# Blocks and gather groups of a sparse two-layer sum: 13 blocks beside ten gather groups, and a gap in the row finishing

### What is the reference?

```python
def spmm(h):
    return jax.ops.segment_sum(adj_val[:, None] * h[adj_col], adj_row, num_segments=N)
h = E
acc = E
for _ in range(LAYERS):          # 2
    h = _l2norm(spmm(h))
    acc = acc + h
graph_item_embs = acc / (LAYERS + 1)
hidden = graph_item_embs[items]
seq_hidden = jnp.take_along_axis(hidden, alias_inputs[..., None], axis=1)
...                              # attention over the 50 items of a session
scores = (W_K * _l2norm(sess_emb)) @ _l2norm(graph_item_embs).T
```

### What was edited?

A slot has ten gathered groups instead of twelve, the last slot four instead of eight. A layer has 13 blocks instead of 11, so that 144 groups of a layer are gathered instead of 152 (1,147 gathers instead of 1,211), and 13 instead of 11 slots hold the 49 steps of a block. The 49 steps are dealt anew over the ten groups. A block covers seven tiles of rows, finished in units of four and three tiles: 28 units a layer instead of 25. Beside the blocks a table says in which group a step of the finishing runs on which engine, so that one group lies between a step and the VectorE or ScalarE step that reads it (ScalarE in group 1, VectorE in group 2, and so on); before, they were in the same group or the next one. In the last slot the finishing is packed into four groups, and the rest follows the last group. GpSimd's index buffer has five places instead of four, and the session indices are computed in groups 1 to 5 of a slot.

```diff
-    MG, BG, LG = 12, 4, 8
+    MG, BG, LG = 10, 4, 4
     SG = MG + BG
     NBK = (NG - MG - LG) // SG
     NSLOT = NBK + 2
     NPG = NG - BG * NBK
-    UT = 4
+    IR = 5
     RW = 96
-    BLK_T = 2 * UT * P
+    ST = 7
+    BLK_T = ST * P
...
-    PARTS = [[5, 5, 3, 5, 3, 5, 3, 5, 3, 4, 4, 4], [5] + [4] * 11]
+    PARTS = [[6, 6, 3, 6, 4, 6, 3, 6, 3, 6], [5] * 9 + [4]]
...
+    DVE_PARTS = [[(0, 0), (2, 1)], [(0, 0), (2, 1), (4, 2)]]
+    PE_PARTS = [[(0, 0)], [(0, 0), (5, 1)]]
+    ACT_PARTS = [[(1, 0)], [(1, 0), (6, 2), (3, 1)]]
...
-            if is_last(m):
-                starts = [(2 * (m - 2), 1), (2 * (m - 2) + 1, 2), (U0, 3), (U1, 4)]
-            else:
-                starts = [(2 * (m - 2), 5), (2 * (m - 2) + 1, 8)]
-            return [(u, k - at) for u, at in starts if 0 <= k - at < (2 if layer == 0 else 4)]
+            if not is_last(m):
+                return []
+            starts = [(m - 2, 0, 0), (m - 2, 1, 1), (NV - 1, 0, 2)]
+            return [(v, h, k - at) for v, h, at in starts if 0 <= k - at < (2 if layer == 0 else 4)]
+
+        def units_beside(m, k, table):
+
+            if not has_finish(m) or is_last(m):
+                return []
+            return [(m - 2, h, part) for h, at in ((0, 0), (1, 3)) for group, part in table if k == at + group]
+
+        def ends(m, k, layer, first, second):
+
+            if not (is_last(m) and k == LG - 1):
+                return []
+            return [(NV - 2 + u // 2, u % 2, part) for u, part in (first if layer == 0 else second)]
...
-            for g in range(4):
+            for g in range(IR):
                 stage_indices(g, g)
```

More of the change, by code:

```diff
@@ L63, in build, with unit @@
     NPG = NG - BG * NBK
-    UT = 4
+    IR = 5
     RW = 96
-    BLK_T = 2 * UT * P
+    ST = 7
+    BLK_T = ST * P
     LATE = 2
[L68 to L79, removed]
+    NV = NT // ST
+    NU = NV * 2
+    assert NG == NBK * SG + MG + LG and SG * EG * N // NNZ == BLK_T and NV * ST == NT and NV == NBK + 1
+    assert MG % IR == 0 and MG % 2 == 0 and LG % 2 == 0 and NPG // MG * MG + LG == NPG
+    def unit(v, h):
+        return v * ST + 4 * h, 4 - h
     CB = NT // 2
@@ L98, in build @@
     IDX_C = L // IDX_L
-    EARLY_T = 3
-    assert EARLY_T + NSLOT == T and 2 * IDX_C + 2 == MG and IDX_C < LG
+    EARLY_T = 2
+    assert EARLY_T + NSLOT - 1 == T and IDX_C == 5 and MG == 10
     SC = 500
@@ L225, in build @@
         idx_l = sb("idx_l", [P, 2, IDX_L])
-        idx_slot = sb("idx_slot", [P, 4, TG], U32)
+        idx_slot = sb("idx_slot", [P, IR, TG], U32)
         edge_slot = sb("edge_slot", [P, 2, 2 * TG])
@@ L234, in build @@
         ident_b = sb("ident_b", [P, CB + 1], BF16)
-        block_at = sb("block_at", [1, NBK], I32)
-        block_n = sb("block_n", [1, NBK], I32)
+        block_at, block_n = (part_of_stage(NBK).bitcast(I32)[0:1, :] for _ in range(2))
         iota = qT
@@ L369, in dve_parts @@
+        def units_beside(m, k, table):
[6 more added lines that the diff above has]
+            return [(NV - 2 + u // 2, u % 2, part) for u, part in (first if layer == 0 else second)]
         def dve_parts(m, k, layer):
             on = finishing(m, k, layer)
-            parts = [(u, 1) for u, d in on if d == 1] + [(u, 0) for u, d in on if d == 0]
@@ L372, in dve_parts @@
[L372 to L375, removed]
+            return units_beside(m, k, DVE_PARTS[layer]) + [(v, h, 1) for v, h, d in on if d == 1] + [(v, h, 0) for v, h, d in on if d == 0] + \
+                [(v, h, 2) for v, h, d in on if d == 2] + \
+                ends(m, k, layer, [(3, 0), (3, 1)], [(3, 0), (2, 2), (3, 1), (3, 2)])
         def pe_parts(m, k, layer):
@@ L378, in pe_parts @@
             on = finishing(m, k, layer)
[L379 to L382, removed]
+            return units_beside(m, k, PE_PARTS[layer]) + [(v, h, 0) for v, h, d in on if d == 0] + [(v, h, 1) for v, h, d in on if d == 2] + \
+                ends(m, k, layer, [(3, 0)], [(3, 0), (2, 1), (3, 1)])
         def act_parts(m, k, layer):
@@ L385, in act_parts @@
             on = finishing(m, k, layer)
[L386 to L392, removed]
-            if layer == 1:
[L395 to L398, removed]
+            return units_beside(m, k, ACT_PARTS[layer]) + [(v, h, 0) for v, h, d in on if d == 1] + [(v, h, 2) for v, h, d in on if d == 3] + \
+                [(v, h, 1) for v, h, d in on if d == 2] + \
+                ends(m, k, layer, [(3, 0)], [(1, 2), (3, 0), (2, 1), (2, 2), (3, 1), (3, 2)])
@@ new lines, in loads_in, with items_in @@
+        def loads_in(m, k, layer):
+            if layer == 1:
+                return [m + EARLY_T] if k == 0 and not is_last(m) else []
+            return [0 if k == 0 else 1] if isinstance(m, int) and m == NBK and k in (0, 5) else []
+        def items_in(m, k, layer):
+            if layer == 1:
+                return (m + EARLY_T, [k - 1]) if 1 <= k <= IDX_C and not is_last(m) else (0, [])
+            if isinstance(m, int) and m == NBK and k not in (0, 5):
+                c = (k - 1) % 5
+                return k // 5, [c] if c < 3 else [3, 4]
+            return 0, []
@@ L412, in finish_late @@
             with eng.If_lt(ordered, one):
[L413 to L418, removed]
+                with eng.Fori(0, NV) as v:
+                    for h in range(2):
+                        for part in range(parts):
+                            finish(v, h, part)
         def session_steps(step, eng):
@@ L489, in _, with store_h1, store_graph @@
             sp.dma_start(base_rows[0:LAST_T, NT - 1, :], E[(NT - 1) * P:N, :]).then_inc(s_base, 16)
-            def store_h1(u):
-                t0, w = unit(u)
-                sp.wait_ge(s_rows, u + 1)
+            def store_h1(v, h):
+                t0, w = unit(v, h)
+                sp.wait_ge(s_rows, v * 2 + h + 1)
                 sp.dma_start(h1_v[:, t0:t0 + w, :], h1_rows[:, t0:t0 + w, :]).then_inc(s_h1, 16)
-            def store_graph(u):
-                t0, w = unit(u)
-                sp.wait_ge(s_rows, NU + u + 1)
+            def store_graph(v, h):
+                t0, w = unit(v, h)
+                sp.wait_ge(s_rows, NU + v * 2 + h + 1)
                 for k in range(COPIES):
@@ L502, in _ @@
             for u in range(NU):
-                store_h1(u)
+                store_h1(u // 2, u % 2)
             for u in range(NU):
-                store_graph(u)
+                store_graph(u // 2, u % 2)
             def store_tile(u):
@@ L536, in _ @@
             pool.wait_ge(s_const, 4)
-            nc.gpsimd.iota(onehot_b[:, NBK * SG + MG:NG].bitcast(I32), [[0, LG]], base=LAST[2][0] * P,
+            nc.gpsimd.iota(onehot_b[:, NBK * SG + MG:NG].bitcast(I32), [[0, LG]], base=(NT - 3) * P,
                            channel_multiplier=0, allow_small_or_imprecise_dtypes=True).then_inc(s_const, 1)
@@ L554, in _, with gather @@
                     pool.wait_ge(s_h1, 16 * NU)
-                def gather(g, i, four, tiles):
-                    slot = four % 2
+                def gather(g, q, tiles):
                     pool.wait_ge(s_gidx, g + (layer * NPG + 1))
@@ L563, in gather @@
                         nc.gpsimd.indirect_dma_start(
[L564 to L572, removed]
+                            out=gath[:, q % 2, j, :], out_offset=None, in_=src,
+                            in_offset=bass.IndirectOffsetOnAxis(
+                                ap=idx_slot[:, (q + layer * NPG) % IR, j:j + 1], axis=0),
+                        ).then_inc(s_gath[q % 2][j], 16)
+                with pool.Fori(0, NPG // MG) as i:
+                    for q in range(MG):
+                        gather(i * MG + q, q, TG)
+                for q in range(LG):
+                    gather(NPG - LG + q, q, TG if q < LG - 1 else TAIL_T)
             pool.wait_ge(s_gr, 16 * NU * COPIES)
@@ L657, in stage_ahead @@
                     act.wait_ge(s_group, n + 3)
[L658 to L661, removed]
+                    at = (k + layer * NPG) % IR
+                    before_last = isinstance(m, int) and m == NSLOT - 2
+                    if is_last(m) or (before_last and k + IR - MG >= LG):
+                        if layer == 0:
+                            stage_indices(k + IR - LG if is_last(m) else k + IR - MG - LG, at)
+                    else:
+                        stage_indices(group_of(m, k + IR), at)
                     if not is_last(m) or k + 2 < LG:
@@ L665, in stage_ahead, with finish @@
                         stage_edges(k + 2 - LG, k % 2)
-                def finish(u, part):
+                def finish(v, h, part):
+                    u = v * 2 + h
                     n = u + layer * NU
-                    t0, w = unit(u)
+                    t0, w = unit(v, h)
                     if part == 0:
@@ L697, in finish_now @@
                     with act.If_eq(ordered, one):
-                        for u, part in parts:
-                            finish(u, part)
+                        for v, h, part in parts:
```

(25 more changed lines are left out.)

### What did one profiled run look like?

One profiled execution on the slowest core, in us unless ns is written; L12 is line 12 of the kernel. 1 busy time (PEld: TensorE's weight loads), 2 busy tenths in 40 slices (PEclk: granted clock), 3 DMA queues, 4 the chain that ended last, 5 costly groups with the idle time before them and its releaser, 6 DMA issues.

```text
span 4347.7 us, 70387 instructions
## 1 busy us (share of the span) xinstructions
PE 3602.4 (83%) x16503; PEld 2356.5 (54%) x16504; DVE 2338.6 (54%) x6972; ACT 2486.8 (57%) x6408; POOL 3135.2 (72%) x3238
## 2 busy tenths in 40 slices
PE   4788889898888835888888888888747999999998
PEld 4566666666666534565566656566523444444443
DVE  5555566655555643455554455554534555555553
ACT  2355556555556421566656666656534777777775
POOL 6777777777777767777777777677757777777770
PEclk6799999989999855989888898888857999999999
DMA  4112221121222221122222222222221444444444
GB/s 124 52 53 59 58 58 56 55 58 56 58 58 59 59 57 54 54 73 61 70 59 70 71 69 61 69 60 70 72 80 51 146 149 155 153 148 148 152 148 161
DMA packets 214756, 360.93 MB, mean 83 GB/s; under 512 B 68040, under 2 KB 145873, under 8 KB 214394
## 3 DMA queue, kind: packets, MB, share of 16 engines
q0 software_dynamic: 103104, 211.36, 17.4%
q1 hardware_dynamic: 99978, 143.62, 9.3%
q10 hardware_dynamic: 11312, 2.61, 0.3%
HBM read 222.16 MB, written 135.20 MB: 82 GB/s over the span
## 4 chain that ended last, share of the span: by engine, by line
PE 40%; issue 17%; POOL 15%; DVE 15%; ACT 7%; DMA 3%; DVEq 2%; ACTq 0%; POOLq 0%; SPq 0%
POOL work L563 12%; PE bank L1483 10%; PE bank L1529 7%; PE bank L1520 5%; PE bank L1637 5%; DVE onehot L926 4%; PE bank L1674 3%; POOL work L588 3%; PE bank L1651 3%; PE bank L1659 2%; DMA work<-in_L_rec_E_dram,idx_slot 2%; ACT stage L704 2%; DVE stage L1130 1%; PE bank L1511 1%; PE bank L1681 1%
## 5 line engine op out<-in xcount | busy, mean ns | idle before, releaser
L563 POOL DMA_INDIRECT work<-h_rows,idx_slot x1211 | 1170.1, 966 | 450.2 <-issue 356.3
L563 POOL DMA_INDIRECT work<-in_L_rec_E_dram,idx_slot x1211 | 1185.1, 979 | 382.3 <-issue 347.1
L1483 PE MATMUL bank<-onehot,work 128*128 128x96 f32 x4844 | 763.3, 313 | 262.9 <-DVE onehot L926 118.9
L588 POOL DMA_INDIRECT work<-graph_rows,sess_idx x800 | 777.4, 972 | 278.8 <-issue 228.5
L752 ACT ACTIVATE stage<-stage 128x288 f32<-128x288 f32 x1078 | 575.3, 534 | 612.2 <-PE bank L1529 516.0
L1529 PE MATMUL bank<-stage 128*128 128x288 f32 x2156 | 827.0, 469 | 91.4 <-ACT stage L704 58.7
L1483 PEld LDWEIGHTS bank<-onehot,work 128*128 128x128 f32 x4844 | 693.6, 221 | 364.2 <-DVE onehot L926 108.1
L1520 PE MATMUL bank<-seq,stage 128*128 128x128 f32 x4312 | 849.3, 325 | 0.0
L1520 PEld LDWEIGHTS bank<-seq,stage 128*128 128x128 f32 x4312 | 635.4, 211 | 83.0
L926 DVE TENSOR_SCALAR onehot<-qT,edge_slot 128x96 f32<-128x96 f32 x2422 | 671.0, 347 | 0.1
L1130 DVE TENSOR_TENSOR stage<-bank,two_lanes 128x256 f32<-128x256 f32 x1078 | 451.8, 420 | 270.9 <-PE bank L1511 233.3
(11 more groups left out here) (206 smaller groups left out, 3689.4 us busy)
## 6 DMA issues: line engine op xcount, KB each, us to landing
out_dram<-seq SPq DMA_DIRECT2D x128, 750.0 KB, 3.5
graph_rows<-seq SPq DMA_DIRECT2D x92, 256.0 KB
work<-in_L_rec_E_dram,idx_slot POOLq DMA_INDIRECT x1211, 2.5
work<-h_rows,idx_slot POOLq DMA_INDIRECT x1211, 2.5
work<-graph_rows,sess_idx POOLq DMA_INDIRECT x800, 2.6
seq<-in_L_rec_E_dram SPq DMA_DIRECT2D x24, 256.0 KB
h_rows<-seq SPq DMA_DIRECT2D x23, 256.0 KB, 2.3
out_dram<-seq SPq DMA_DIRECT2D x16, 250.0 KB, 2.4
```

Source lines behind the costliest of these rows:

```text
L563: nc.gpsimd.indirect_dma_start(out=gath[:, slot, j, :], out_offset=None, in_=src, in_offset=bass.IndirectOffsetOnAxis(ap=idx_slot[:, four, ...
L588: nc.gpsimd.indirect_dma_start(out=ring[:, c % RING, i, :], out_offset=None, in_=graph_dram, in_offset=bass.IndirectOffsetOnAxis(ap=sess_i ...
L1483: last = nc.tensor.matmul(bank[0][:, 0:RW], gath[:, slot, j, :], onehot[:, j, 0:RW], start=(j == 0), stop=(j == tiles - 1))
```

### What were the times without the change?

| | before |
|---|---|
| median of 3 runs | 4345.7 us (4345.07 to 4346.28) |
| the profiled execution's own time | 4349.54 us |
| its span | 4347.7 us |
| PE busy (TensorE matmul) | 3602.4 us, 83% |
| PEld busy (weight load) | 2356.5 us, 54% |
| DVE busy (VectorE) | 2338.6 us, 54% |
| ACT busy (ScalarE) | 2486.8 us, 57% |
| POOL busy (GpSimd) | 3135.2 us, 72% |
| gathers of layer 0 and of layer 1 (L563) | 1211 each |
| chain that ended last | PE 40%, issue 17%, POOL 15%, DVE 15%, ACT 7% |

### Did it help?

New time over old: 1.0139, so slower.

The changed kernel takes 4406.3 us (4401.9 to 4412.5), beside 4346.0 us of the kernel before: a ratio of 1.0139, with a 95% interval from 1.0121 to 1.0156. It is 60 us slower. The profiled execution has a span of 4406.4 us, 58.7 more than before.

A forecast was written before the change was run, and what follows sets the result against it. With GpSimd needing only 100 us, TensorE and its partners set the slot: 13 x (109 + 110.5) against 11 x (123.1 + 130.3) adds 67 us, and 100 saved outside the blocks gives -33 us: 4315 us, range 4255 to 4400.

The forecast's parts named there:

- the limit moves from GpSimd to TensorE: Block slots: ten groups need 100 us of GpSimd, so TensorE with its partners sets the slot.
- TensorE's own work in a slot: Layer 0 slot: TensorE's 108 us lose two groups of 16 matmul records, 4.4 us, leaving 104 us.
- what remains beside that work: TensorE's idle time: some 6 us stay in layer 0, about half goes in layer 1; slots 109 and 110.5 us.
- half of its 21 us removed by the gap in layer 1: Layer 1 slots: the gap removes about half of TensorE's 21 us of idle time.
- the stretches outside the blocks: Six groups a layer go, 120 us in all; 20 given back for the packed finishing, so 100 us saved.
- The row that the prediction had for it: Layer 1: VectorE, held by the finishing's norms, makes TensorE wait; 56.8 us in 1,000 us.
- such a rise from the gap: TensorE's clock in layer 1: from 0.87 nearer to layer 0's 0.93, counted as 3 us a slot.
- The other side: Clock unchanged, ScalarE's root steps hold TensorE as before: slots 112 and 115.5 us, about 4420 us; slower had chance 0.35.

### Why was the prediction wrong?

The main cause of the loss is the number of blocks. A slot, the 49 steps of one block beside its gathered groups, became shorter, 112.75 us in layer 0 and 115.5 in layer 1 instead of 122.8 and 129.5, but a layer has 13 of them instead of 11. 13 x 228.2 us against 11 x 252.3 are 192 us more, and what lies outside the blocks gave back only 133. With the gap in the finishing (one group between a step of it and the engine that reads the step) in both, 13 blocks beside ten groups take 4406 us and 11 blocks beside twelve groups 4281: by the ratios to the kernel before (1.0139 and 0.9842) the two more blocks of each layer cost 3.0%, about 129 us. What the change brings with the blocks (units of four and three tiles, 49 steps dealt over ten groups, five places for indices, a packed last slot) was not measured apart from their number. The gap is a gain. Alone, with the finishing of a slot also started five groups earlier, it makes the kernel 70 us faster; without the gap, but with the earlier start, the 13 blocks take 4461 us. The change put a gain of 50 to 70 us and a loss of 110 to 130 us together.

**Right: the limit moves from GpSimd to TensorE.** The prediction held that GpSimd sets the slots of layer 0 before, and that ten groups would leave it time to spare. Before, a slot of layer 0 took 122.8 us and GpSimd needed about 121 of them; after, the slot takes 112.75 us, GpSimd needs 102, and its wait for VectorE to free a buffer went from 2 to 10.9 us a slot. TensorE is busy for 101.9 of the 112.75 us. With 46 instead of 49 steps in each block the kernel took 112 us less, 3.3 us a slot in layer 0 and 6.5 in layer 1, so the steps of the block do set the slot, in layer 0 with some slack.

**Right: TensorE's own work in a slot.** It was put at 104 us in layer 0; in layer 1 the prediction's terms (109 us, less 4.4 for two gathered groups and 3 for a better clock) give about 102. Measured are 101.9 and 100.2.

**Wrong: what remains beside that work.** This is the step that failed. Slots of 109 and 110.5 us were expected, with some 6 us of TensorE's idle time left in layer 0, and half of its 21 us removed by the gap in layer 1. Measured are 112.75 and 115.5 us: TensorE idles 10.9 us a slot in layer 0 (14.5 before) and 15.2 in layer 1 (20.9 before). Part of the miss is the sum itself: 102 us of work and half of 21 us of idle time are about 112 us for layer 1, not 110.5, which is some 21 us of the total. The 8.7 us of the two slots together, 13 times, are 113 us. The whole error is 92 us (59 more instead of 33 less): the stretches outside the blocks took 33 us off it, since they gave 133 us instead of 100, and 12 came from reading the two slots before as 253.4 us instead of 252.3.

**Where the idle time stayed.** The waits did not go, they changed places. Here are groups of TensorE in the kernel before, ten whole slots of layer 0 and then ten of layer 1 (busy us, mean ns, idle us just before them, and what ended it):

```profile
L1483 PE MATMUL bank<-onehot,work 128*128 128x96 f32 x1920 | 263.3, 284 | 76.0 <-DMA work<-in_L_rec_E_dram,idx_slot 42.2 <-DVE onehot L926 15.9 <-issue 14.5
L1511 PE MATMUL bank<-stage,ident_b 49*128 49x128 bf16 x490 | 113.4, 235 | 24.7 <-DVE stage L1130 24.1
...
L1529 PE MATMUL bank<-stage 128*128 128x288 f32 x980 | 385.9, 480 | 54.8 <-ACT stage L704 39.9
L1511 PE MATMUL bank<-stage,ident_b 49*128 49x128 bf16 x490 | 114.9, 238 | 76.8 <-DVE stage L1130 76.8
L1500 PE MATMUL bank<-ident,stage 128*128 128x128 f32 x80 | 17.7, 360 | 44.9 <-DVE stage L1255 44.9
```

And in the changed kernel, twelve slots of each layer, where L1483, L1511 and L1529 are L1497, L1526 and L1544:

```profile
L1497 PE MATMUL bank<-onehot,work 128*128 128x96 f32 x1921 | 244.2, 281 | 31.2 <-issue 17.5 <-DVE onehot L940 13.6
L1526 PE MATMUL bank<-stage,ident_b 49*128 49x128 bf16 x588 | 134.5, 232 | 48.3 <-DVE stage L1144 48.3
...
L1544 PE MATMUL bank<-stage 128*128 128x288 f32 x1176 | 474.9, 491 | 101.0 <-ACT stage L719 84.0
L1526 PE MATMUL bank<-stage,ident_b 49*128 49x128 bf16 x588 | 138.6, 239 | 66.1 <-DVE stage L1144 62.6 <-ACT stage L719 3.5
```

In layer 0 the idle time ahead of the gathered matmuls fell from 7.6 to 2.6 us a slot, as the prediction had it. But the idle time ahead of the matmul that spreads a step's column numbers (L1511, L1526), nearly all of it waiting for VectorE, rose from 2.5 to 4.0 us, and the idle time ahead of the closing matmul of a step from 3.2 to 4.1 us (32.2 us in the ten slots, 49.3 in the twelve). In layer 1 the wait for the second norm (L1500, 4.5 us a slot) is gone, and the idle time ahead of L1511 fell from 7.7 to 5.5 us. But the idle time ahead of the closing matmul, most of it waiting for ScalarE, rose from 5.5 to 8.4 us. The gap itself has a part in that: with 13 blocks the wait for ScalarE there is 84.0 us in twelve slots with the gap and 30.5 without it. In all the gap removed 3.2 us of layer 1's idle time a slot beside 13 blocks, and 3.6 beside 11, and not half of 21. The row that the prediction had for it, 56.8 us of waiting for VectorE in 1,000 us, is 7.4 us a slot and so less than the half.

**ScalarE's part.** The gap took away what it was made for: VectorE's waits for the two norms of layer 1, 125 us in ten slots before, are 0 after. But it moved no work off ScalarE. Each root of the finishing makes ScalarE load a function table for it and another to go back. So it stands in the changed kernel (times of ScalarE in layer 1: start, duration, line, operation):

```profile
2215.60 0.27 ACT L689 ACTIVATE hsT<-bank 128x128 f32<-128x128 f32 x1
...
2216.51 0.23 ACT L689 ACTIVATION_READ_ACCUMULATOR stage<-bank 128x1 f32 x1
2216.76 1.28 ACT L694 ACT_TABLE_LOAD   x1
2218.05 0.21 ACT L694 ACTIVATE row_h_norm<-row_h_sq 128x4 f32<-128x4 f32 x1
2218.28 1.28 ACT L766 ACT_TABLE_LOAD   x1
2219.57 0.53 ACT L766 ACTIVATE stage<-stage 128x288 f32<-128x288 f32 x1
```

From the first square of the unit at 2215.60 us to the next row weight at 2219.57 ScalarE does nothing for the block for 4 us, and the steps of a block follow each other in 1.3 to 1.6 us. A gap of one group lets VectorE work on, but TensorE needs ScalarE in every step. With a copy in place of the roots, so that no table is loaded, the same 13-block kernel took 4259 us instead of 4406, 147 us less. Most of it is in layer 1, where the slot is 9.7 us shorter; in layer 0 it is 1.7 us shorter, so most of the idle time of layer 0 has other causes. The Trainium skill, in the section "What ACT_TABLE_LOAD costs" of "ScalarE: Activation LUTs", gives a load 1283 ns and a drain of about 1380 ns with it. The load agrees (1.28 us here); of a drain these lines show nothing, since the load starts 0.02 us after the read before it and the root follows it at once.

**The change of slots.** At the changes of blocks TensorE waits for VectorE. In this one of layer 1 the block before has ended, TensorE works off one gathered group and the first two matmuls of the new block, and the next step starts after a wait of 3.65 us (TensorE of the changed kernel; in brackets the idle time and what ended it):

```profile
2189.55 2.02 PE L1497 MATMUL bank<-onehot,work 128*128 128x96 f32 x16 [1.19 <-issue]
2191.50 0.28 PE L1526 MATMUL bank<-stage,ident_b 49*128 49x128 bf16 x2
2195.43 0.28 PE L1526 MATMUL bank<-stage,ident_b 49*128 49x128 bf16 x1 [3.65 <-DVE stage L1144]
2195.65 1.22 PE L1535 MATMUL bank<-seq,stage 128*128 128x128 f32 x4
...
2201.51 0.71 PE L1535 MATMUL bank<-seq,stage 128*128 128x128 f32 x4
```

The chain of work that ended last goes through VectorE here, at the head of the loop over the slots (L417; DVEq is VectorE's sequencer, "issue" is time in which it waits for nothing that the profile shows):

```profile
2189.69 0.06 DVEq L417
2189.75 3.53 issue
2193.28 0.09 DVEq L417
```

At the 10 changes of layer 0 and the 11 of layer 1 where the loop jumps back, about 5.5 to 6 us pass on VectorE from the addition that ends the block to the addition of the next gathered group; at the two changes of layer 0 that are written out ahead of and behind the loop it is 2.9 us. What VectorE spends the time on is not shown. The kernel before has the same stop (5.6 to 6.2 us in layer 1); in its layer 0 a part of it lay under the wait for gathers that the change removed.

**The clock falls behind such a pause.** The stretch behind that wait and the one after it (length, then busy us of TensorE, its weight loads, VectorE, ScalarE and GpSimd, then the granted clock, the DMA share and GB/s):

```profile
2195.40:2201.30 5.90, 5.87 (x19) 3.93 (x19) 3.33 (x12) 2.21 (x7) 4.45 (x5) 0.51 0.19 54
2201.50:2212.00 10.50, 10.18 (x61) 7.28 (x60) 5.13 (x16) 7.34 (x20) 5.14 (x6) 1.00 0.12 33
```

For 5.9 us behind the wait the granted clock is 0.51, the lower of its two levels (1.2 GHz), though TensorE is busy throughout; four matmul records that take 0.71 us at the full 2.4 GHz take 1.22. Behind each of the 21 changes where the loop jumps back the clock of the first 6 us is 0.50 to 0.55. The Trainium skill says in "TensorE: Matmul & The Clock Gate", section "What's actually happening", that "the default state is throttled, and activity releases the throttle"; the trace agrees. So such a pause costs more than itself, and the two more blocks bring two more of them in each layer.

With the copy in place of the roots TensorE idled only 2.7 us a slot less in layer 1, since its wait for VectorE rose (103.9 us in twelve slots instead of 62.6) while that for ScalarE fell (10.5 instead of 84.0), but it was also busy for 7.0 us less with the same matmuls (clock 0.94 instead of 0.89). The prediction hoped for such a rise from the gap; the gap left ScalarE's waits and the changes of slots.

**The other side was named.** The strongest case against the forecast was a clock that stays as it is and root steps that hold TensorE as before, slots of 112 and 115.5 us and about 4420 us. The numbers are close to what happened, and for layer 1 so is the reason; in layer 0 the roots are worth 1.7 us a slot, so that its 112 came out right for another reason. Slower had a chance of 0.35 and should have had more: nothing in the rows showed that ScalarE's work would shrink, and the one row that stood for layer 1's idle time covered less of it than was written off.

### What carries over to other kernels?

When work is moved from one engine to another near its limit, price the moved work in the slots of the engine that receives it: here 64 gathers a layer, about 80 us of GpSimd, were exchanged for two blocks, with which TensorE's busy time in the block slots of a layer grew by 108 to 133 us (13 x 100.2 - 11 x 108.6 in layer 1, 13 x 101.9 - 11 x 108.3 in layer 0). A gap in a schedule frees the engine that waits, and not the one that does the work being waited for; ask which engine still has a long unbroken piece (here 4 us with two table loads) in a loop of 1.5 us. Idle time that one wait leaves can be taken by the next: give each wait its own row and its own us a slot before writing a share of the idle time off. Where a change has two parts, measure each alone: one part here was a gain of 1.6% hidden in a loss of 1.4%.

### What did the hardware show that was not expected?

With fewer columns in one matmul of a step TensorE ran at a lower clock, in one run of each kernel. With the closing matmul of a step cut from 288 to 192 columns the kernel before ran layer 1 at a granted clock of 0.77 instead of 0.87, was busy for 1097.6 us of ten slots instead of 1085.8, and took 4372 us beside 4351. Its idle time in all was about the same, 20.7 us a slot instead of 20.9, and the sessions and scores of that run kept their clock of 0.96; the cause of the fall is not shown. The changed kernel with the same cut fell from 0.94 to 0.91 in layer 0 and from 0.89 to 0.87 in layer 1, and got 93 us back where 230 were expected. In this kernel, taking columns away from a matmul was therefore no clean way to measure what they cost: leaving out three of 49 steps kept the clock (0.94 and 0.95, 0.89 and 0.90) and was the better test.

Where a loop jumps back, VectorE stood still, for 3.53 us in the place shown, with no wait that the profile shows, and TensorE behind it: the addition of the next gathered group came about 5.5 to 6 us after the end of a block there, and 2.9 us after it where the same code stands ahead of the loop or behind it.
